# A two-layer graph network with experts: the first edge phase's last two sums move into the next step, and the last experts' outputs are added to the output tensor tile by tile

**Profiler page.** How to read it: one execution, slowest core, us unless ns; L and a number is a source line. 1 busy time by engine, 2 the same in 40 slices (tenths; PEclk the granted TensorE clock), 3 DMA queues, 4 the chain that set the end, 5 groups by cost and what they waited for, 6 DMA issues and landing times.

```text
span 2610.6 us, 41936 instructions
## 1 busy us (share of the span) xinstructions
PE 1709.0 (65%) x9654; PEld 1224.8 (47%) x9655; DVE 1728.5 (66%) x6181; ACT 1097.1 (42%) x3445; POOL 1612.1 (62%) x1586
## 2 busy tenths in 40 slices
PE   2567777777867405029986608888888888785291
PEld 2245555555645204025654405656666566564160
DVE  7777776777766785972223428878878778788251
ACT  3344444454443011211211007868777677672020
POOL 0466566566655888887777766656656565530525
PEclk7778788778777757557786758999989989997595
DMA  4233333333378610000000133333333335852353
GB/s 115 79 88 92 86 94 92 84 93 89 88 83 77 119 22 3 2 2 3 2 3 3 8 95 95 99 82 93 98 81 93 82 87 82 84 55 66 99 161 115
DMA packets 164176, 188.90 MB, mean 72 GB/s; under 512 B 89142, under 2 KB 130592, under 8 KB 163961
## 3 DMA queue, kind: packets, MB, share of 16 engines
q0 software_dynamic: 66816, 141.22, 28.0%
q1 hardware_dynamic: 83702, 31.43, 4.9%
q10 hardware_dynamic: 13444, 13.93, 1.7%
HBM read 156.49 MB, written 28.88 MB: 71 GB/s over the span
## 4 chain that ended last, share of the span: by engine, by line
PE 24%; DVE 18%; issue 16%; POOL 3%; DMA 3%; DVEq 3%; ACT 2%; SPq 0%; POOLq 0%; ACTq 0%
PE bank L733 5%; DVE work L1700 4%; PE bank L936 4%; PE bank L899 3%; DVE acc_all L1710 2%; PE bank L969 1%; PE bank L1030 1%; PE bank L1022 1%; POOL tmp_all L659 1%; POOL x_by_expert L640 1%; DMA work<-edges_by_src 1%; ACT rows L1194 1%; PE bank L825 1%; PE bank L970 1%; PE bank L967 1%
## 5 line engine op out<-in xcount | busy, mean ns | idle before, releaser
L591 POOL DMA_INDIRECT work<-table_gnn,small x496 | 484.4, 977 | 369.3 <-issue 176.5
L574 POOL DMA_INDIRECT edges_by_src<-stage_pay,stage_pos x400 | 543.3, 1358 | 121.9 <-issue 115.2
L1700 DVE TENSOR_REDUCE work<-bank 125x4 f32<-125x512 f32 x496 | 305.5, 685 | 81.0 <-PE bank L838 80.9
L753 PE MATMUL bank<-acc_all,work 125*128 x992 | 209.3, 310 | 180.3 <-DVE small L1548 179.3
L763 PE MATMUL bank<-work 128*125 128x257 f32 x992 | 295.1, 457 | 37.7 <-DVE work L1628 37.0
L763 PEld LDWEIGHTS bank<-work 128*125 128x125 f32 x992 | 222.0, 232 | 87.7 <-DVE work L1628 43.0
L1548 DVE CUSTOM_DVE_ANT_0 bank<-work,bank 128x256 f32<-128x256 f32 x496 | 200.0, 446 | 88.6 <-ACT small L1095 57.1
L615 POOL DMA_INDIRECT rows<-table_gnn,work x176 | 174.9, 994 | 130.1 <-PE bank L733 64.3
L1095 ACT ACTIVATE work<-bank 125x1024 bf16<-125x1024 bf16 (+4 forms) x179 | 103.3, 587 | 323.7 <-PE bank L883 149.9
L834 PE MATMUL bank<-work,ident_n 125*125 125x512 bf16 x496 | 205.5, 414 | 36.9 <-DVE work L1700 36.9
L753 PEld LDWEIGHTS bank<-acc_all,work 125*128 125x128 bf16 x992 | 90.6, 101 | 262.3 <-DVE small L1548 195.6
(11 more groups left out here) (493 smaller groups left out, 3831.6 us busy)
## 6 DMA issues: line engine op xcount, KB each, us to landing
work<-table_gnn,small POOLq DMA_INDIRECT x496
x_by_expert<-work ACTq DMA_DIRECT2D x1, 7168.0 KB, 23.9
tmp_all<-x_by_expert SPq DMA_DIRECT2D x14, 512.0 KB, 5.1
y_by_expert<-work SPq DMA_DIRECT2D x14, 512.0 KB, 3.2
edges_by_src<-stage_pay,stage_pos POOLq DMA_INDIRECT x400, 2.6
table_gnn<-rows ACTq DMA_DIRECT2D x1, 3295.9 KB
table_gnn<-rows ACTq DMA_DIRECT2D x1, 3137.2 KB
x_rows<-in_x_dram SPq DMA_DIRECT2D x1, 3125.0 KB
```

Source lines behind the costliest of these rows:

```text
L574: pool.indirect_dma_start(out=buckets[which], out_offset=bass.IndirectOffsetOnAxis(ap=stage_pos[par][:, c:c + 1], axis=0), in_=stage_pay[p ...
L591: pool.indirect_dma_start(out=far0[slot % 2][:, j, 0:S0], out_offset=None, in_=table0, in_offset=bass.IndirectOffsetOnAxis(ap=ebuf0[slot % ...
L753: mm = pe.matmul(bank[1 + j % 5][:, 0:S0], hot_n0[slot % 2][:, j * 128:(j + 1) * 128], parts0[q][:, bass.ds(blocks[j // SUB] * SP, S0)], s ...
L1700: dve.tensor_reduce(tile_max[slot % 2][:, j, :], bank[(slot * T + j) % 3][0:BN, :].rearrange("p (h e) -> p h e", h=H), AX.X, ALU.max).then ...
```

**Old kernel.**

| what | value |
|---|---|
| time, median of 3 runs | 2604.1 us (2598.0 to 2604.8) |
| the profiled execution's own time | 2612.44 us |
| its span in the trace | 2610.6 us |
| granted TensorE clock, mean | 0.791 |
| busy: PE / DVE / POOL / ACT | 65% / 66% / 62% / 42% |
| first edge phase's additions (L1642), first and last start | 157.7 us and 894.6 us |

**Reference program.**

```python
# x: 3125 x 256 f32, 50000 edges (src, dst), dst sorted; c = 1
x = x + hyperbolic_gnn(layernorm(x))      # first edge phase
x = x + ffn_4_experts_top2(layernorm(x))
x = x + gat_4_heads(layernorm(x))         # second edge phase
x = x + ffn_32_experts(layernorm(x))      # the last experts

# inside hyperbolic_gnn, for each edge:
msg = logmap(x[src], x[dst], c) * edge_weight[:, None]   # dot products, norms, sqrt, log
agg = segment_sum(msg, dst, num_segments=N)

# ffn_32_experts:
idx = argmax(xf @ router_w.T + router_b, axis=-1)
h   = relu(einsum('nd,ndh->nh', xf, W1[idx]) + b1[idx])   # 256 -> 64
out = relu(einsum('nh,nhd->nd', h, W2[idx]) + b2[idx])    # 64 -> 256
```

**Change tried.** In the first edge phase sums 2 and 3 of a step, and the additions that take them, are made in the next step: TensorE makes them at the start of its body, VectorE adds one before the square root and one beside it; a last pair follows the loop. The near rows of tiles 9 to 11 come right after sum 0, those of 12 to 15 after sum 1. ScalarE makes both halves of the one-hot matrices of step n+2 before it serves the logarithm, and reads the norms of tiles 4 to 8 right after it. The gathered rows are signalled for every 4 tiles where it was every 8.

In the last experts the output starts as x_rows, stored whole while the router works. Each row carries its number as a 257th element through x_by_expert. GpSimd adds each finished tile of 128 rows to the output in DRAM, with an indirect DMA that adds, at the rows that the numbers name (padding rows hold N and are out of bounds). y_by_expert, the gather back and the five additions are gone. The copies of each tile's expert weights move from GpSimd to ScalarE.

```diff
@@ PE, edges0
+                if left < NH - 1:
+                    sums0(n - 1, slot + 5, 2)
+                    sums0(n - 1, slot + 5, 3)
                 near(range(0, 9))
                 if left >= 2:
                     turn0(n + 2, slot + 2, 0)
                 sums0(n, slot, 0)
+                near(range(9, 12))
                 sums0(n, slot, 1)
-                near(range(9, 12))
-                sums0(n, slot, 2)
-                near(range(12, 14))
-                sums0(n, slot, 3)
-                near(range(14, T))
+                near(range(12, T))
                 if left >= 2:
                     turn0(n + 2, slot + 2, 1)
@@ ACT, edges0
-                if left >= 1:
-                    near_norms(n + 1, slot + 1, range(4))
                 if left >= 2:
                     if left < NH - 1:
                         act.wait_ge(S["hot_w_ready"], n * IPH)
                     own_nodes0(n + 2, slot + 2, 0)
+                if left >= 1:
+                    near_norms(n + 1, slot + 1, range(4))
+                if left >= 2:
+                    own_nodes0(n + 2, slot + 2, 1)
                 serve(lambda: act.activation(es[15], es[14], ACT.Ln))
+                if left >= 1:
+                    near_norms(n + 1, slot + 1, range(4, 9))
                 if left >= 2:
                     hot_copies0(n + 2, slot + 2, 0)
-                    own_nodes0(n + 2, slot + 2, 1)
                 if left >= 1:
-                    near_norms(n + 1, slot + 1, range(4, T))
+                    near_norms(n + 1, slot + 1, range(9, T))
@@ DVE, dot
-                if j % HALF == 0:
-                    dve.wait_ge(S[f"got0_{slot % 2 * 2 + j // HALF}"], lap * (16 * HALF) + 16 * HALF)
+                if j % SUB == 0:
+                    dve.wait_ge(S[f"got0_{slot % 2 * IPH + j // SUB}"], lap * (16 * SUB) + 16 * SUB)
@@ DVE, edges0
-                root(sn, big, q, by_series, early_dot)
+                add_before(2)
+                root(sn, big, q, by_series, beside_root)   # add_before(3) at i == 5
...
                 next_dots(4, 5, 6, 7)
                 add_sums0(n, 0, blocks[0])
+                next_dots(8, 9, 10, 11)
                 add_sums0(n, 1, blocks[1])
-                next_dots(8, 9, 10, 11)
-                add_sums0(n, 2, blocks[2])
-                next_dots(12, 13)
-                add_sums0(n, 3, blocks[3])
-                next_dots(14, 15)
+                next_dots(12, 13, 14, 15)
@@ SP, the last experts
+            sp.wait_ge(S["out_ready"], 1)
+            load(out.rearrange("(b p) f -> p b f", p=BN), x_rows[:, :, :], "out_stored")
...
-            for g in range(XGS):
-                sp.wait_ge(S["y_ready"], XG * (g + 1))
-                sp.dma_start(tiles_of(y_sorted, g), ys[g % 3]).then_inc(S[f"y_stored_{g % 3}"], 16)
...
@@ POOL, the last experts
-            for b in range(NB):
-                pool.indirect_dma_start(
-                    out=tmp3[:, b, :], out_offset=None, in_=y_sorted,
-                    in_offset=bass.IndirectOffsetOnAxis(ap=place[:, b:b + 1], axis=0)).then_inc(S[f"back_{b // CH}"], 16)
+            pool.wait_ge(S["out_stored"], 16)
             for t in range(XT):
+                g = t // XG
                 if t % XG == 0:
+                    pool.wait_ge(S[f"xs_{g % XR}"], 16 * (g // XR + 1))
+                pool.wait_ge(S["y_ready"], t + 1)
+                take_wait()
                 pool.indirect_dma_start(
+                    out=out, out_offset=bass.IndirectOffsetOnAxis(ap=xs[g % XR][:, t % XG, D:D + 1].bitcast(I32), axis=0),
+                    in_=ys[g % 3][:, t % XG, :], in_offset=None, bounds_check=N - 1, oob_is_err=False,
+                    compute_op=ALU.add).then_inc(S[f"y_added_{g % 3}"], 16)
@@ ACT, the last experts
+            def weights_of(t, e):
+                if t >= 3:
+                    act.wait_ge(S["hid_ready"], t - 2)
+                copy(b1_e[t % 3], b1_s[:, bass.ds(e, 1)])
+                copy(w1_e[t % 3], W1_s[:, :, bass.ds(e * 64, 64)]).then_inc(S["w1_ready"], 1)
...
+                if t + 2 < XT:
+                    weights_of(t + 2, experts[(t + 2) % XG])
@@ DVE, the last experts
-            for i in range(NC):
-                c = slice(i * CH, (i + 1) * CH)
-                dve.wait_ge(S[f"back_{i}"], 16 * CH)
-                tt(x_rows[:, c, :], x_rows[:, c, :], tmp3[:, c, :], ALU.add).then_inc(S["out_ready"], 1)
```

More of the change, by code:

```diff
@@ L129, in gnn_moe_kernel @@
     table0 = nc.dram_tensor("table_gnn0", [N, S0], F32, kind="Internal").ap()
-    x_sorted = nc.dram_tensor("x_by_expert", [XT * 128, D], F32, kind="Internal").ap()
-    y_sorted = nc.dram_tensor("y_by_expert", [XT * 128, D], F32, kind="Internal").ap()
+    x_sorted = nc.dram_tensor("x_by_expert", [XT * 128, D + 1], F32, kind="Internal").ap()
     table1 = nc.dram_tensor("table_gnn1", [N, S1], F32, kind="Internal").ap()
@@ L281, in gnn_moe_kernel @@
         eh2g = cut(2 * PN).rearrange("p (m n) -> p m n", n=PN)
-        zeros = work[:, 12000:12000 + D]
+        zeros = work[:, 12000:12000 + D + 1]
         at[0] = 0
@@ L298, in gnn_moe_kernel @@
         xT_e = [cut_acc(2 * 128).rearrange("p (k n) -> p k n", k=2) for _ in range(3)]
-        xs = [tmp_all[:, i * XG * D:(i + 1) * XG * D].rearrange("p (t f) -> p t f", f=D) for i in range(XR)]
+        xs = [tmp_all[:, i * XG * (D + 1):(i + 1) * XG * (D + 1)].rearrange("p (t f) -> p t f", f=D + 1) for i in range(XR)]
         ys = [work[:, 9300 + i * XG * D:9300 + (i + 1) * XG * D].rearrange("p (t f) -> p t f", f=D) for i in range(3)]
@@ L340, in gnn_moe_kernel @@
                  "stats_ready rows_ready table1_ready table1_written "
-                 "ebuf0_0 ebuf0_1 ebuf0_2 got0_0 got0_1 got0_2 got0_3 ebuf_0 ebuf_1 ebuf_2 got_0 got_1 got_2 hot_w_ready "
+                 "ebuf0_0 ebuf0_1 ebuf0_2 got0_0 got0_1 got0_2 got0_3 got0_4 got0_5 got0_6 got0_7 ebuf_0 ebuf_1 ebuf_2 got_0 got_1 got_2 hot_w_ready "
                  "local_ready abs_ready msg_act hot_e_ready turned hot_n_ready dot_mm nd_read dot_read "
@@ L347, in gnn_moe_kernel @@
                  "counts_mm place_ready quads_ready sorted xs_0 xs_1 xs_2 xs_3 xs_4 xs_5 tile_turned tile_copied w1_ready "
-                 "l1_mm hid_ready l2_mm y_ready y_stored_0 y_stored_1 y_stored_2 back_0 back_1 back_2 back_3 back_4 "
+                 "l1_mm hid_ready l2_mm y_ready y_added_0 y_added_1 y_added_2 "
                  "mm_act read_act mm_dve read_dve logit_mm gates_ready gates_turned gT_ready out_ready out_stored").split()
@@ L492, in load_tiles @@
                     sp.wait_ge(S["tile_turned"], XG * (g - XR + 1))
+                    sp.wait_ge(S[f"y_added_{g % 3}"], 16 * XG * ((g - XR) // 3 + 1))
                 sp.dma_start(xs[g % XR], tiles_of(x_sorted, g)).then_inc(S[f"xs_{g % XR}"], 16)
+            sp.wait_ge(S["out_ready"], 1)
+            load(out.rearrange("(b p) f -> p b f", p=BN), x_rows[:, :, :], "out_stored")
             sp.wait_ge(S["quads_ready"], 1)
             sp.wait_ge(S["sorted"], 16 * NB)
-            for g in range(XR):
+            for g in range(XGS):
                 load_tiles(g)
-            for g in range(XGS):
-                sp.wait_ge(S["y_ready"], XG * (g + 1))
-                sp.dma_start(tiles_of(y_sorted, g), ys[g % 3]).then_inc(S[f"y_stored_{g % 3}"], 16)
-                if g + XR < XGS:
-                    load_tiles(g + XR)
-            for i in range(NC):
[L505 to L508, removed]
+            sp.wait_ge(S["out_stored"], 16)
+            for i in range(3):
+                sp.wait_ge(S[f"y_added_{i}"], 16 * XG * len(range(i, XGS, 3)))
         @block.gpsimd
@@ L593, in slot_rows @@
                                 in_offset=bass.IndirectOffsetOnAxis(ap=ebuf0[slot % 3].bitcast(I32)[:, j * 4:j * 4 + 1], axis=0))\
-                                .then_inc(S[f"got0_{slot % 2 * 2 + j // HALF}"], 16)
+                                .then_inc(S[f"got0_{slot % 2 * IPH + k}"], 16)
                 for n in range(2):
@@ L641, in _ @@
                     out=x_sorted, out_offset=bass.IndirectOffsetOnAxis(ap=place[:, b:b + 1], axis=0),
-                    in_=rows[:, b, 0:D], in_offset=None).then_inc(S["sorted"], 16)
-            pool.wait_ge(S["quads_ready"], 1)
-            pool.wait_ge(S["w4_loaded"], 64)
+                    in_=rows[:, b, 0:D + 1], in_offset=None).then_inc(S["sorted"], 16)
+            pool.wait_ge(S["out_stored"], 16)
             for t in range(XT):
+                g = t // XG
                 if t % XG == 0:
[L647 to L657, removed]
-            for b in range(NB):
+                    pool.wait_ge(S[f"xs_{g % XR}"], 16 * (g // XR + 1))
+                pool.wait_ge(S["y_ready"], t + 1)
+                take_wait()
                 pool.indirect_dma_start(
-                    out=tmp3[:, b, :], out_offset=None, in_=y_sorted,
-                    in_offset=bass.IndirectOffsetOnAxis(ap=place[:, b:b + 1], axis=0)).then_inc(S[f"back_{b // CH}"], 16)
```

(41 more changed lines are left out.)

**Predicted.** The prediction took VectorE's waits to bound the first edge phase, where no engine is full, and TensorE the experts, with GpSimd's adds pacing the new end. 2604 - 60 - 42 = 2502, leaned to 2508 us; 8 in 10 between 2472 and 2550.

**Outcome.** Change in run time: -3.1%.

The changed kernel takes 2521.9 us (median, 2521.0 to 2525.4), the kernel before in the same session 2602.2 us: a ratio of 0.9689, 95% interval 0.9670 to 0.9709, or some 80 us less. The prediction was 2508 us, in a range from 2472 to 2550.

What follows compares the result with a forecast made beforehand.

Steps and rivals of the forecast that it cites:

- in the edge phase VectorE's waits set the pace, and 2.0 us a step could be taken: First edge phase: no engine full in a 24.1 us step; VectorE's waits set GpSimd's slot wait; 2.0 us a step saved.
- The chain was to grow by the moved additions alone: First edge phase: of two sums moved into the next chain, only the additions, 423 ns each, can lengthen it.
- the 4.9 us of waits: First edge phase: VectorE's waits per step before dot products and additions, put down to ScalarE's norms and TensorE's sums.
- The bound that was named: First edge phase: GpSimd's own pace, about 21 us of a 24.1 us step, caps the gain at 3.1 us a step.
- The warning: First edge phase: the second one-hot half may hold the logarithm, one reason to take 2.0 us a step; no separate size.
- 31 steps gain alike, 60 us: First edge phase: 31 steps at 2.0 us each give 60 us.
- GpSimd's 56 adds at the gathers' pace of 1.5 us take 84 us, 42 us saved: Last experts: adds at 1.5 us each run 84 us from about 2474 us, ending some 2568 us with landing; 42 us saved.
- the 10 us that the forecast set around the adds: End of the last experts: landing and some longer adds move the end from 2558 us to some 2568 us.
- The room that ScalarE was said to have for the weights: Last experts: ScalarE, busy 20.3 us of 80, can take over the copies of the expert weights.
- The strongest case against: Last experts: adds at 4 us a tile take 224 us for 84; with 20 us phase gain, about 2680 us; slower: 0.04.
- a new wait that it didn't name: First edge phase: some of the gain may meet a new wait, so the forecast leans from 2502 to 2508 us.

**Why the prediction was right, and which of its terms were mis-sized.**

The forecast was 2508 us, and the kernel took 2521.9 us, 80 us (3.1%) less than before. The direction and both mechanisms held; of the sizes in the sum, two were off by much: the number of steps that gain, and the price of an add.

**What made the kernel faster.** Two savings that add up. In the first edge phase VectorE waited less for TensorE's sums and ScalarE's norms (4.35 us a step before, 1.77 after), so an ordinary step took 22.05 us where it took 23.92. At the end, the way from the last finished expert tile to the end of the span fell from 58 to 9 us, as the stores, the gather back and the additions behind it are gone, while the tiles themselves took 102 us where they took 78, held up by GpSimd's adds. With the first edge phase's part alone the kernel took 2551.5 us (ratio 0.977), with the last experts' part alone 2585.2 us (0.992), and the product is 0.969, the ratio of both together. In the traces they are 52 us (last gather of the edge phase at 807.9 us, before at 859.9) and 26 us (from the first finished expert tile to the end, 110.7 us, before 136.5).

**Step: in the edge phase VectorE's waits set the pace, and 2.0 us a step could be taken.** Right. Of a step of 23.92 us VectorE waited 1.93 us for ScalarE's norms and 2.42 us for TensorE's sums. After the change it waits 0.05 and 1.72 us, and the step is 22.05 us: 1.87 us less, and 2.3 us less in the fastest trace of this code (21.66). Two smaller things went otherwise than forecast. The chain was to grow by the moved additions alone, 2 x 0.42 us; up to the weighted one-hots it grew by 1.5 us, from 10.31 to 11.84, of which 0.4 us is a longer pause of VectorE where it loads block registers. And the 4.9 us of waits that were all put down to ScalarE and TensorE held 9.5 us in 400 (0.6 us a step) for gathered rows, which is what the last five steps turned out to hang on. The bound that was named, GpSimd's own pace near 21 us, wasn't reached.

**Which half of the reordering did it.** Deferring two sums carries more than half of it, together with TensorE's new order of the near rows and the finer signals of the gathers, which weren't tested apart. With ScalarE's order put back and the sums still deferred a step took 22.74 us (23.92 before, 21.66 to 22.05 with both), and the last gather came 15 us later than with both; the times, ratio 0.9738 for 0.9689, have overlapping intervals. With ScalarE's new order alone, beside the last experts' part, a step took 23.59 us, and the time was the same as without it (ratio 0.9916 for 0.9918): VectorE's wait for norms of 31 us in 400 vanished, and its wait for sums rose by nearly as much, from 38.2 to 64.5 us. Here taking away one of two waits in a row gained nothing until the other was shortened. The warning that the second half of the one-hot matrices might hold up the logarithm didn't come true: the weighted one-hots start 1.1 us after the logarithm both before and after.

**Step: 31 steps gain alike, 60 us. Mis-sized: the last five steps gained nothing.** Steps 25 to 29 took 136.1 us before and 136.3 us after. Items hold 512 edges of one block of destinations; the 25 blocks fill 105 of the 124 items, and the other 19, from step 26 on, are padding, whose edges all named row 0 of the table. VectorE takes a step's rows in the step before, so it meets them from step 25 on. The gather of one and the same row kept the DMA engines busy 0.80 of the time at 67 GB/s, where other steps have 0.38 at 98 GB/s. VectorE waited 6.9 us a step for the rows there, and 4.4 us before the change: most of what it no longer waited for sums and norms it waited for rows. With the padding's edges naming 512 different rows, and nothing else changed, the same five steps took 105.7 us, the DMA share there fell to 0.29, and the whole kernel took 2486.5 us. So a limit that the change doesn't touch took its share of the gain. It could be read in the page before: in the DMA row of the 40 slices the digit goes from 3 to 7 and 8 at the end of the phase (slices 11 and 12, counted from 0) while GB/s don't rise.

```profile
DMA  4233333333378610000000133333333335852353
GB/s 115 79 88 92 86 94 92 84 93 89 88 83 77 119 22 3 2 2 3 2 3 3 8 95 95 99 82 93 98 81 93 82 87 82 84 55 66 99 161 115
```

The prediction took its rows from 400 to 800 us, and all but the last few steps there are ordinary ones.

**Step: GpSimd's 56 adds at the gathers' pace of 1.5 us take 84 us, 42 us saved. Mis-sized: an add takes 1.86 us, 104 us for all, and 26 us were saved.** The instruction took 1.56 us and 0.30 us of issue, where the gathers it was sized by took 1.20 + 0.30. With the adding left out of the same instruction (same rows, indices and bounds check) it took 0.98 us in the one run made, the stage went at TensorE's 1.43 us a tile, and from the first finished tile to the end it took 85.7 us instead of 110.7. So the adding costs GpSimd 0.58 us a tile, and makes GpSimd the limit of a stage that TensorE had set. 56 x (1.86 - 1.5) = 20 us is more than the miss of 16 us, since the 10 us that the forecast set around the adds took 6. The room that ScalarE was said to have for the weights was there: without the adding it was busy 35 of 81 us while TensorE kept its pace. The strongest case against, 4 us for each add, was far off: the adds land in 3.7 us at the median, but they overlap. The Trainium skill, "DMA: Bandwidth & Descriptors", section "SWDGE vs HWDGE vs iDMA", ties accumulation during a DMA to GpSimd's queue; no run here tried another queue.

**The sum.** 52 + 26 = 78 us in place of 60 + 42 = 102, from which the forecast had taken 6 off for a new wait that it didn't name; the wait for gathered rows in the last five steps was such a one, and cost the 10 us (5 x 2.0) that these steps were to give. The rest to the measured 80 us is within the uncertainty of the times.

**What to carry to other kernels.**

In a chain of engines that wait for one another, list each wait of a step and ask what the engine will wait for next when it is gone: here one engine's new order alone gained nothing, and the moved sums without it more than half. Multiply a gain per step only by the steps that have that limit, and look at the last steps of a loop by themselves; here the padding, whose gathers all pointed at one row, made the slowest steps of the phase. When a DMA takes over arithmetic, size GpSimd's instruction by that form and not by a plain gather of the same bytes.

**What the runs showed of the hardware that I had not expected.**

- Indirect gathers whose 128 indices all name one row are slow: the DMA share was 0.80 at 67 GB/s, and 0.29 at 82 GB/s when the same padding gathers named different rows, with 31 us less in five steps of the first edge phase.
- The cost of an indirect DMA on GpSimd depends on its form, for 128 rows of 1 KB: 0.98 us for a bounds-checked write to the output, 1.56 us when it adds. The sort into x_by_expert, 125 rows of 1028 bytes without a bounds check, takes 1.18 us; what makes it longer than the first wasn't tested.
- When TensorE was held back by GpSimd's adds, its granted clock fell from 1.00 to 0.50 (2.4 to 1.2 GHz): it was busy 32.0 of 32 us at 1.00, then 26.7 of 30 at a mean of 0.92, and from 2470 us on 20.0 of 20 at 0.50, with 3.2 matmuls a microsecond where it had made 5.6. With the adds made plain writes it stayed at 1.00 for the whole stage. In the changed kernel this costs nothing that the trace shows, as GpSimd goes from add to add with 0.30 us between them to the end.
